# Layer 1's first norm to layer 3's rows as one chunked stage, with the first-edge scores sent inside it

**Profile.** One profiled execution on the slowest core, in us unless ns is written; L12 is line 12 of the kernel. 1 busy time (PEld: TensorE's weight loads), 2 busy tenths in 40 slices (PEclk: granted clock), 3 DMA queues, 4 the chain that ended last, 5 costly groups with the idle time before them and its releaser, 6 DMA issues. The chain is left out here.

```text
span 9613.9 us, 193785 instructions
## 1 busy us (share of the span) xinstructions
PE 6706.1 (70%) x41926; PEld 5578.7 (58%) x41927; DVE 6465.1 (67%) x12225; ACT 1574.5 (16%) x4579; POOL 6425.2 (67%) x7772
## 2 busy tenths in 40 slices
PE   5999999996488287777776269995588800167443
PEld 4788778885377176666666247772377700056333
DVE  3444444444677687777775258887488899999336
ACT  1111111110211144444442001111100000011000
POOL 2777777771288277777777658881077788877772
PEclk9999999999699699999997589996599955599556
DMA  4777777774277176666666799991089932399654
GB/s 119 206 208 209 207 207 207 208 210 128 71 211 210 40 213 208 207 208 209 209 208 211 162 179 270 270 272 33 15 228 259 261 83 73 85 256 253 164 159 115
DMA packets 2114543, 1742.94 MB, mean 181 GB/s; under 512 B 377277, under 2 KB 1838704, under 8 KB 2114272
## 3 DMA queue, kind: packets, MB, share of 16 engines
q1 hardware_dynamic: 1218134, 819.30, 29.2%
q10 hardware_dynamic: 710140, 472.87, 19.8%
q0 software_dynamic: 186160, 449.72, 16.7%
HBM read 1289.62 MB, written 453.29 MB: 181 GB/s over the span
## 5 line engine op out<-in xcount | busy, mean ns | idle before, releaser
L1591 POOL DMA_INDIRECT z_xg<-table,srci x1664 | 1892.3, 1137 | 507.1 <-issue 475.7
L1162 POOL DMA_INDIRECT sorted<-m_rows,srci x1612 | 1608.6, 998 | 532.5 <-issue 439.8
L464 POOL DMA_INDIRECT g_xg<-table,srci x1612 | 1579.8, 980 | 491.1 <-issue 453.4
L1458 PE MATMUL n_ps<-n_row,n_oh 128*128 128x257 f32 x3712 | 883.9, 390 | 214.9 <-DVE n_row L1434 198.1
L483 PE MATMUL g_psg<-g_wg,g_eT 128*128 128x136 f32 x3224 | 1027.9, 475 | 0.0
L1651 PE MATMUL z_ps<-z_wrow,z_oh 128*128 128x132 f32 x3712 | 649.6, 330 | 485.5 <-DVE z_wrow L1815 250.9
L1458 PEld LDWEIGHTS n_ps<-n_row,n_oh 128*128 128x128 f32 x3712 | 678.4, 190 | 420.3 <-issue 339.8
L1651 PEld LDWEIGHTS z_ps<-z_wrow,z_oh 128*128 128x128 f32 x3712 | 559.8, 229 | 575.3 <-issue 544.9
L500 PE MATMUL g_psx<-scores,g_hot 128*128 x3608 | 835.8, 362 | 71.0 <-DVE e_score L591 69.1
L483 PEld LDWEIGHTS g_psg<-g_wg,g_eT 128*128 128x128 f32 x3224 | 769.5, 324 | 190.9 <-issue 190.9
L500 PEld LDWEIGHTS g_psx<-scores,g_hot 128*128 128x128 f32 x3608 | 807.1, 329 | 86.2 <-issue 85.0
(11 more groups left out here) (400 smaller groups left out, 12951.2 us busy)
## 6 DMA issues: line engine op xcount, KB each, us to landing
n_row<-sorted SPq DMA_DIRECT2D x464, 520.0 KB, 4.4
z_buf<-gathered ACTq DMA_DIRECT2D x464, 256.0 KB, 3.6
g_keys<-dst_row ACTq DMA_DIRECT2D x451, 256.0 KB
ag_buf<-gated SPq DMA_DIRECT2D x451, 256.0 KB, 3.3
m_keys<-dst_row ACTq DMA_DIRECT2D x451, 256.0 KB
gathered<-z_xg SPq DMA_DIRECT2D x416, 256.0 KB
gated<-g_y SPq DMA_DIRECT2D x403, 256.0 KB
g_eT<-in_attr_t SPq DMA_DIRECT2D x402, 256.0 KB
```

What stands on the lines that cost most here:

```text
L464: nc.gpsimd.indirect_dma_start(out=xg[:, u, j, :], out_offset=None, in_=v.table[:, :], in_offset=bass.IndirectOffsetOnAxis(ap=v.srci[:, t: ...
L1162: nc.gpsimd.indirect_dma_start(out=v.sorted[:, :], out_offset=bass.IndirectOffsetOnAxis(ap=place[:, t:t + 1], axis=0), in_=rows[:, u, j, : ...
L1458: last = nc.tensor.matmul(ps[u % 4][:, 0:ROW], oh[:, u, j, :], row[:, u, j, 0:ROW], start=(j == 0), stop=(j == G - 1))
L1591: nc.gpsimd.indirect_dma_start(out=xg[:, u, j, :], out_offset=None, in_=v.table[:, :], in_offset=bass.IndirectOffsetOnAxis(ap=v.dsti[:, t: ...
```

**Timings so far.**

| what | value |
|---|---|
| time, median of 3 runs | 9617.4 us |
| the profiled execution's own time, its span | 9615.68 us, 9613.9 us |
| busy: PE, DVE, ACT, POOL | 6706.1, 6465.1, 1574.5, 6425.2 us |
| PE busy in the stages that change: transposes L1892, L239 | 39.8, 23.3 us |
| four products L1908 (wx, wa, m1, m2) | 14.9, 14.4 and 12.8 + 15.7 us |
| bias and output products L1975, L1976; rows L245 | 39.6, 39.8; 35.4 us |
| one ACT pass over 6400 columns (L1938) | 5537 ns |
| one DVE pass over 6400 columns (L931) | 6826 ns |
| 49 sends of first-edge scores, L1571 | 6968.9 to 7039.5 us, the median one 959 ns |
| 1664 gathers, L1591, starts of the first and the last | 7042.3 and 9440.5 us |

**Task.**

```python
edge_index = jnp.stack([src, dst])
edge_index_t = jnp.stack([src, dst], axis=1)
x = _layernorm(x + _L0_gnn_ref(...), axis=-1)      # edge gate, 8-head softmax over edges
x = _layernorm(x + _L1_gnn_ref(...), axis=-1)      # one-head attention, sum over edges
x = _layernorm(x + _L2_gnn_ref(...), axis=-1)
x = _layernorm(x + _L3_gnn_ref(...), axis=-1)

def _layernorm(x, axis=-1, eps=1e-05):
    m = jnp.mean(x, axis=axis, keepdims=True)
    v = jnp.var(x, axis=axis, keepdims=True)
    return (x - m) / jnp.sqrt(v + eps)

# layer 2: no attention; a sum of edge features, then a small network on every node
edge_aggr = jnp.zeros((n, HIDDEN), dtype=x.dtype).at[row].add(edge_features)
combined = jnp.concatenate([x, edge_aggr, global_expand], axis=-1) @ W_c + b_c
h = jax.nn.softplus(combined @ W1 + b1)
h = jax.nn.softplus(h @ W2 + b2)
return h @ W3 + b3

# layer 3: 4 heads, each node keeps its 8 highest scores per head
h = (x @ W).reshape(N, H, C)
e = jnp.einsum('ehc,hc->eh', x_i, a_i) + jnp.einsum('ehc,hc->eh', x_j, a_j)
e = jax.nn.leaky_relu(e, negative_slope=0.2)
mask = jax.vmap(lambda eh: _topk_mask_1h(eh, row, TOP_K), in_axes=1, out_axes=1)(e)
e = jnp.where(mask, e, -jnp.inf)
...                                                 # softmax over the kept edges of a node
out = jax.ops.segment_sum(alpha[:, :, None] * x_j, row, num_segments=N)
out = out.reshape(N, H * C)
return jax.nn.elu(out)
```

**Change tried.** The four stages between layer 1's edge work and layer 3 become one block, `stage_tail`, that walks the 50 node blocks in 13 chunks of four (the last of two). Engines work in turns: in turn i the chunk i enters, chunks i-1 to i-4 are in the later layers of the network, and chunks whose second norm is done go through a turn to `table` rows. The first norm is cut in three parts and the second in four. Squares of both norms are computed on ScalarE; the staging copies that VectorE made ahead of each transpose are gone, and most evictions from PSUM go through ScalarE at 512 columns. The first-edge scores are sent by GpSimd as each chunk's scores are ready. In the last layer GpSimd begins with the wait for the index loads.

```diff
@@ -1567,10 +1567,6 @@
         with nc.Block() as block:
             @block.gpsimd
             def _(pool):
-                for b in range(NB):
-                    nc.gpsimd.indirect_dma_start(
-                        out=v.firsts[:, :], out_offset=bass.IndirectOffsetOnAxis(ap=v.base[:, b:b + 1], axis=0),
-                        in_=v.scores[:, b, H:2 * H], in_offset=None).then_inc(s_first, 16)
                 pool.wait_ge(s_fl, 48)
                 nc.gpsimd.indirect_dma_start(
                     out=start[:, :], out_offset=None, in_=v.table[:, :],
...
                 pipeline(act, GS, (keys, 0), ring=U)
-                act.wait_ge(s_first, 16 * NB)
+                act.wait_ge(v.s_firsts, 16 * NB)
                 act.wait_ge(s_start, 16)
                 act.wait_ge(s_flag, 10)
                 act.wait_ge(s_hot, 2 * GS)
...
-def stage_mlp(nc, v, aggr):
-
-
...
+def stage_tail(nc, v, acc):
+    CB, LAG = 4, 4
+    NCH = -(-NBX // CB)
+    H = 4
+    size = lambda c: min(c * CB + CB, NBX) - c * CB
+    nodes = lambda a, z: slice(a * CB, min(z * CB, NBX))
+
+    norm1, norm2 = ((0, 3), (3, 7), (7, NCH)), ((0, 4), (4, 8), (8, 11), (11, NCH))
+    ends2 = {z - 1 + LAG: n for n, (_, z) in enumerate(norm2)}
+    turn3, t = {}, 0
+    for a, z in norm2:
+        for c in range(a, z):
+            t = max(t + 1, z - 1 + LAG + 3)
+            turn3[t] = c
+    turns = t + 3
+    number, seen = {}, 0
+    for i in range(turns):
+        if i < NCH:
+            number["x", i], seen = seen, seen + 1
+        if i in turn3:
+            number["y", turn3[i]], seen = seen, seen + 1
+
+...
+                for c in range(NCH):
+                    sp.wait_ge(s_row, c + 1)
+                    sp.dma_start(table[:, c * CB:c * CB + size(c), :], row[:, c % 3, 0:size(c), :]).then_inc(s_st[c % 3], 16)
+                for u in range(3):
+                    sp.wait_ge(s_st[u], 16 * ((NCH - u + 2) // 3))
+
+            @block.gpsimd
+            def _(pool):
+                for b in range(NB):
+                    pool.wait_ge(s_sc, b // CB + 1)
+                    nc.gpsimd.indirect_dma_start(
+                        out=v.firsts[:, :], out_offset=bass.IndirectOffsetOnAxis(ap=v.base[:, b:b + 1], axis=0),
+                        in_=v.scores[:, b, H:2 * H], in_offset=None).then_inc(v.s_firsts, 16)
 
+...
+            @block.tensor
+            def _(pe):
+                for c in range(NCH):
+                    if c >= 2:
+                        pe.wait_ge(s_ac, c - 1)
+                    for j in range(size(c)):
+                        last = nc.tensor.transpose(ps_t[c % 2][:, j * P:(j + 1) * P], acc[:, c * CB + j, C + 1:2 * C + 1],
+                                                   v.ident[:, :])
+                    last.then_inc(s_at, 1)
+                pe.wait_ge(s_w, 16 * (10 + CB))
+...
+                def combined(c):
+                    n = size(c) * P
+                    if c:
+                        pe.wait_ge(s_c0, c)
+                    nc.tensor.matmul(ps_0[:, 0:n], wt["wa"][:, :], at[:, c * CB * P:c * CB * P + n], start=True, stop=False)
+                    pe.wait_ge(s_xt, number["x", c] + 1)
+                    nc.tensor.matmul(ps_0[:, 0:n], wt["wx"][:, :], xt[:, c % 2, 0:n], start=False, stop=True).then_inc(s_z0, 1)
+
+...
+                def rows(c):
+                    if c:
+                        pe.wait_ge(s_row, c)
+                    pe.wait_ge(s_xt, number["y", c] + 1)
+                    for j in range(size(c)):
+                        last = nc.tensor.matmul(ps_r[:, j // 2, j % 2 * W:(j % 2 + 1) * W], x3[:, c % 2, j * P:(j + 1) * P],
+                                                v.tables[2].rhs[:, 0:W], start=True, stop=True)
+                    last.then_inc(s_rw, 1)
+
+                for i in range(turns):
+                    if 0 <= i - LAG < NCH:
+                        outputs(i - LAG)
+                    if 0 <= i - 3 < NCH:
+                        hidden2(i - 3)
+                    if 0 <= i - 2 < NCH:
+                        hidden1(i - 2)
+                    if 0 <= i - 1 < NCH:
+                        combined(i - 1)
+                    if i < NCH:
+                        pe.wait_ge(s_x1, 1 + sum(i >= z for _, z in norm1))
+                        turn(number["x", i], i * CB, size(i))
+                    if i - 1 in turn3:
+                        rows(turn3[i - 1])
+                    if i in turn3:
+                        c = turn3[i]
+                        pe.wait_ge(s_x2, 1 + sum(c >= z for _, z in norm2))
+                        turn(number["y", c], c * CB, size(c))
+
+            @block.scalar
+            def _(act):
+...
+                def root(n, a, z):
+                    act.wait_ge(s_var, n + 1)
+                    nc.scalar.activation(r[:, nodes(a, z)], r[:, nodes(a, z)], ACT.Sqrt).then_inc(s_rt, 1)
+                    nc.scalar.preload_act_table_set("natural_log_exp_and_others")
+
+                def softplus(n, c):
+                    k = size(c) * P
+                    z, bias = (ps_1, ps_2)[n], (b1, b2)[n]
+                    t = tt[:, n, c % 2, 0:k]
+                    if c >= 2:
+                        act.wait_ge(s_h[n], c - 1)
+                    act.wait_ge(s_z[n], c + 1)
+                    nc.scalar.activation(t, z[:, 0:k], ACT.Abs, bias=bias[:, 0:1]).then_inc(s_abs[n], 1)
+                    act.wait_ge(s_abs[n], c + 1)
+                    nc.scalar.activation(t, t, ACT.Exp, scale=-1.0).then_inc(s_exp[n], 1)
+                    act.wait_ge(s_exp[n], c + 1)
+                    nc.scalar.activation(t, t, ACT.Ln, bias=1.0).then_inc(s_log[n], 1)
+
+                for c in range(NCH):
+                    act.wait_ge(s_at, c + 1)
+                    nc.scalar.activation(at[:, c * CB * P:(c * CB + size(c)) * P], ps_t[c % 2][:, 0:size(c) * P],
+                                         ACT.Copy).then_inc(s_ac, 1)
+...
+                    if i - 1 in turn3:
+                        c = turn3[i - 1]
+                        if c >= 3:
+                            act.wait_ge(s_st[c % 3], 16 * (c // 3))
+                            act.wait_ge(s_sc, c - 2)
+                        act.wait_ge(s_rw, c + 1)
+                        for h in range(size(c) // 2):
+                            last = nc.scalar.activation(row[:, c % 3, 2 * h:2 * h + 2, :],
+                                                        ps_r[:, h, 0:2 * W].rearrange("p (t w) -> p t w", t=2), ACT.Copy)
+                        last.then_inc(s_row, 1)
+                    if i in turn3:
+                        c = turn3[i]
+                        if c >= 2:
+                            act.wait_ge(s_rw, c - 1)
+                        act.wait_ge(s_tr, number["y", c] + 1)
+                        nc.scalar.activation(x3[:, c % 2, 0:size(c) * P], ps_t[number["y", c] % 2][:, 0:size(c) * P],
+                                             ACT.Copy).then_inc(s_xt, 1)
+...
+                    if i in ends2:
+                        square(3 + ends2[i], *norm2[ends2[i]])
+                    if i - 1 in ends2:
+                        root(3 + ends2[i - 1], *norm2[ends2[i - 1]])
...
             @block.vector
             def _(dve):
+                link = chain(dve, s_ln)
+...
+                def scaled(k, a, z):
+                    n = nodes(a, z)
+                    dve.wait_ge(s_rt, k + 1)
+                    link(nc.vector.reciprocal(r[:, n], r[:, n]))
+                    link(nc.vector.tensor_tensor(v.X[:, n, :], v.X[:, n, :], wide(r, a, z), ALU.mult))
+...
+                A, B, D = norm1
+                link(nc.vector.tensor_scalar(inv[:, :], acc[:, :, C], 1e-30, None, ALU.max))
+                link(nc.vector.reciprocal(inv[:, :], inv[:, :]))
+                add_mean(*A)
+                means(*A)
+                away(*A)
+                dve.wait_ge(s_g, 1)
+                nc.vector.tensor_tensor(cc[:, :], ps_o[:, 0:1], bc[:, :], ALU.add).then_inc(s_cc, 1)
+                add_mean(*B)
+                variance(0, *A)
+                means(*B)
+                scaled(0, *A)
+                dve.sem_inc(s_x1, 1)
+                for i in range(turns):
+                    if 0 <= i - LAG < NCH:
+                        c = i - LAG
+                        dve.wait_ge(s_mo, c + 1)
+                        here = flat(v.X[:, nodes(c, c + 1), :])
+                        nc.vector.tensor_tensor(here, ps_o[:, 0:size(c) * P], here, ALU.add).then_inc(s_sum, 1)
+                    if 0 <= i - 3 < NCH:
+                        softplus(1, i - 3)
+                    if 0 <= i - 2 < NCH:
+                        softplus(0, i - 2)
+                    if i - 2 in turn3:
+                        c = turn3[i - 2]
+                        dve.wait_ge(s_row, c + 1)
+                        nc.vector.tensor_copy(v.scores[:, nodes(c, c + 1), :], row[:, c % 3, 0:size(c), C:W]).then_inc(s_sc, 1)
+                    if i == 0:
```

(152 more changed lines are left out.)

23 lines of the change are left out of this document (added).

**After the run.** The edit saved 2.8% of the run time.

The changed kernel takes 9350.77 us (median of 4 runs, 9334.92 to 9362.31), the kernel before 9618.16 us beside it: a ratio of 0.9721, 95% interval [0.9704, 0.9738], 267 us less. The profiled execution is the longest of the four, 9362.31 us with a span of 9360.1 us, so the two traces differ by 253.8 us.

The account below looks back on a forecast made before the run. In the old stages nothing is full and engines run one after another; the end hangs on the gathers' start. 9617 - 214 - 46 = 9357 us; predicted 9355 us, 8 in 10 between 9300 and 9415.

Parts of the forecast that it names:

- the two parts: Stages from layer 1's norm to the table rows shortened, 214 us; gathers of the last layer begun earlier, about 46 us.
- The turns: Chunked stage: 25 turns after 20 us, 13 full near 10 us, about 12 light near 5; stage about 210 us.
- some dozen: Old stages: VectorE walks all 6400 columns some dozen times at 6.83 us a pass.
- The way to a slower kernel: Turns cost 18 us each at low clock, stage 450 us or more, gathers' gain eaten; 9645 us; slower 0.02.
- Sending inside the stage costs little: First-edge score sends moved into the chunked stage cost little, as GpSimd is idle there.
- The gathers set the end: From 8900 us on the sums follow the gathers, so the end hangs on when the gathers begin.
- The gain from their start: Last layer: gathers no longer begin behind 49 sends, 74 us in; gain about 46 us.
- nearly all kept to the end: Of the about 46 us from the gathers' earlier start, nearly all lasts to the kernel's end.

**Why the prediction was right, and which of its steps were off.**

The main cause of the measured gain is that the stretch from layer 1's norm to the table rows went from 423.9 to 201.7 us: 222 of the 254 us between the two traces. The rest is the gathers' earlier start, worth 40 us net, and 1 us at the end, less 9 us lost in unchanged code. The forecast of 9355 us (9300 to 9415) had 214 and 46 us for the two parts, and 9350.8 us were measured.

**What shortens the stretch.** Overlap of chunks does the larger part of it, and less work the rest. Going back step by step from the chunked stage with the sends in the last layer, 179.5 us: with both norms done for all blocks at once it takes 211.3 us; with, besides, each chunk through all layers before the next enters, 320.2 us; the four old stages take 423.9. So overlap between chunks is 141 of the 244 us, and most of it, 109 us, is the overlap of the network's layers; the kernel without it took 9508.9 us where the one with it took 9393.9. The last 104 us separate the unoverlapped chunks from the old stages. The old stages had some overlap of their own, from block to block, but no more than is left with one chunk at a time: the busy times of PE, VectorE and ScalarE, added and divided by the length of the stretch, give 1.20 before (507 us in 424), 1.21 with one chunk at a time (388 in 320), 1.57 with the norms at once (332 in 211) and 2.02 in the chunked stage (363 in 180). So the 104 us go with 120 us less of busy time. They were not split further; one part is that before the network VectorE waited 10.1 us for weights to load, and 2.1 us in the new stage. The shares still depend on the order of undoing. VectorE's busy time fell from 238 to 122 us, and 59 us of such work put back into the chunked stage made it 33 us longer.

**The turns were forecast too slow.** In a turn each chunk in flight passes one layer. The prediction had 25 turns after 20 us of lead, 13 full ones of 10 us and 12 light ones of 5, and took PE's products at about 210 us. The rows that it names add up to 236 us, as records of different rows overlap; together PE was busy 214 us before, at a granted clock of 0.56. The lead was right, 21.7 us, and so were VectorE's 115 and ScalarE's 120 us: 122 and 115 were measured. (Only the "some dozen" passes of VectorE before were in truth 17, with two shorter ones.) But full turns took 8.4 us (twelve of them from 6599.1 to 6699.5, at a clock of 0.90), the rest about 4, and PE was busy 125 us at a clock of 0.77 over the stage. (0.5 and 1.0 are the clock's two levels, 1.2 and 2.4 GHz; a value between them is a mean over both.)

**Two things make PE's time shorter.** One is the clock. With both norms done for all blocks at once, the network's turns took 86 us with PE busy 95% at a clock of 0.96; one chunk at a time they took 196 us with PE busy 67% at 0.67. The same 482 matmul records of the stage cost 114 us there and 165 here, so overlap paid twice. By the Trainium skill, page "TensorE: Matmul & The Clock Gate", section "What's actually happening", the clock follows how busy PE has been recently; these windows agree. The other, as far as the rows tell, is fewer and wider products: one chunk at a time PE was still busy 49 us less than before, at a clock of 0.66 against 0.56 and with 482 records in place of 580. Adding the bias of the network's output layer alone cost 26.0 us there in 26 records, where it had cost 39.6 in 100.

**The way to a slower kernel** was turns of 18 us at the low clock. Even with one chunk at a time, a chunk's whole passage through five turns took 15 us (196 us for 13 chunks), and the kernel stayed 103 us ahead of the one before.

**"Sending inside the stage costs little" was the step that failed.** The reason given was that GpSimd is idle there. It is, for the first 123 us, as no scores exist until the second norm's first part is done: the first send is at 6677.2 us, and 49 sends at 1.26 us and more take 71 us, to 6748.6, while the rest of the stage was done at about 6727. With the sends put back in the last layer the stage took 179.5 us, 22.2 less. In the old, slower table stage the same sends kept pace and cost 4.4 us. The two misses, a stage 30 us faster than forecast and 22 us of late sends, cancel but for 8 us, and the 6 us that the gathers gave less take back most of these. That is luck: the total came out closer than its parts.

**The gathers set the end, as forecast.** With the new stage kept and only the sends back ahead of the gathers, the kernel took 9367.2 us, although its stage was 22 us shorter: from the last layer's start to the last gather it needed 41.7 us more. With the old stages kept and only the sends moved, it took 9564.8 against 9614.6 us, and the same stretch was 39.1 us shorter. From about 8750 us on PE is busy 42% and VectorE a third, while GpSimd issues 80 gathers per 100 us.

**The gain from their start was 40 us, not 46.** The prediction let the first group of four gathers go once the indices have landed, and the second wait for two lookups. That came true: the first gather starts 59.8 us earlier in the last layer than before, and the second group 46.7 us earlier, at 32.5 us into the layer in place of 79.2, behind a wait of 6.0 us for the lookup. What failed is "nearly all kept to the end": from there to the last gather another 6.7 us are lost. In all, the run from the first gather to the last grew from 2398.2 to 2418.0 us. Some 14 us of that is time in the gathers themselves (1906.4 against 1892.3 us): the earliest now lie beside VectorE's setup scans, and two took 4 us beside scans of 3.62 us; before, sends lay there and took 4 us in their stead. Another 5 us are waits for the lookup's pace (12.4 against 7.6 us). All five kernels with the sends ahead of the gathers, the one before among them, have runs of 2393 to 2399 us; the two with the early start have 2418 and 2419. By the Trainium skill, page "SBUF — State Buffer", section "SBUF: two separate sides", GpSimd is locked out of the port pair it shares with VectorE while VectorE runs an operation in a two-port perf mode, and cannot write the descriptors of a DMA that it issues. The stretched gathers fit a lock of that kind; that a scan holds the pair is not shown, as no run here took the scans away.

**What to carry to other kernels.**

Where a run of stages has no engine near full (here VectorE led with 238 of 424 us), sum each engine's time as it would be after the change: the largest is a floor, here 127 us of PE, and chunks that flow through all the layers come nearer to it, here 180 us. PE's share of such a sum depends on its clock, which was 0.56 in the old stages and 0.79 in the overlapped one. Moving work to an idle engine is free only if its input exists early enough; set its rate (49 sends of 1.26 us, 62 us) against the time between first input and stage end (50 us), as an overrun holds up every engine that waits at the border. And where a serial stream of gathers sets the end, look at what stands ahead of it in its queue, and at what will run beside its first items once it starts sooner.

**What the runs showed beyond that.**

- Splitting the norms into parts beside the network was worth 32 us, where 75 had been expected: with the norms done at once, the network's turns shrank to 5 us. Work hidden in turns of engines that are two thirds busy is paid for in part.
- The Trainium skill, page "Perfetto Trace Analysis", section "Optimizing Scalar/DVE Operations", says that larger operations can improve throughput if the engine is saturated, as each instruction has an overhead of its own. ScalarE was not saturated here (115 of 202 us), but the overhead shows: its copy from PSUM took 277 ns at 128 columns in the old table stage and 0.60 us at 512 in the new one, so four small ones cost 1.1 us where one large one costs 0.6.
- The code ahead of the changed stage is the same in all seven kernels, yet their traces reach the stage between 6526.5 and 6553.8 us. Differences below about 25 us between single traces need the stretches compared one by one, from stage start to first gather to last gather.
